# A four-layer residual kernel: the order of the setup, the selection's layout and one PSUM bank

### Which function is being tuned?

```python
K = 2.0 * einsum('hn,hnl->hl', Ct, exp(P)).real        # L0: one 512-tap filter per channel
x = x + mask * (causal_conv(x, K) + x * D[:, None])    # by FFT; mask by the first lengths
y = einsum('bet,bt->be', x, mask2) / length            # L1: a mean per batch and channel
x = x + x * sigmoid(conv5(y, conv_w))[:, :, None]      #     five taps across the channels
lora = lora_B @ lora_A * 0.5                           # L2: quantized weight plus lora
w = quantize(weight + lora, codebook, exp(scale_log)) + lora
x = x + x @ w.T
x = x + einsum('bct,bcd->bdt', x, W[condition])        # L3: a 32 x 32 matrix per batch
```

### What was edited?

The lora product moves behind the transposes of x, which now begin at once; the selection moves behind the filters, its identity is added by GpSimd and no longer by a matmul, and its trip through DRAM is issued among the Hankel loads. The rows of the output, and with them g_hi and g_lo, are ordered batch first. GpSimd writes masked pairs so that the mean's reduction reads neighbours, in four buffers instead of two. Two pairs instead of one are merged after each quantization step. The turned weight and its two parts are made inside the convolution, and the lower matrices g_lo leave it. Group 4 of the last stage gets the bank psX[0].

```diff
-X_BEFORE_SIN_V, X_BEFORE_COEFS = 4, 8
-MERGES = (1, 1, 1)
-CATCH_UP = 12
+X_AT = (4, 6, 12)
+X_EVAC_AT = (1, 4, 6, 10)
+MERGES = (2, 2, 2)
+PARTS = (0, 1, 2)
+TURN_WEFF, LOWER_WEFF = 11, 12
+CATCH_UP = 11
...
-        mtmp = fU[:, :, :, :].rearrange("p k h a -> p k (h a)")
+        mtmp = [fU[:, k, :, :].rearrange("p h a -> p (h a)") for k in range(2)]
+        mtmp += [tV[:, k * H // 2:(k + 1) * H // 2, :].rearrange("p h r -> p (h r)") for k in range(2)]
...
-        o_rows = out.rearrange("(g b) h l -> g h b l", b=GB)
+        o_rows = out.rearrange("(g b) h l -> g (b h) l", b=GB)
...
-        o_banks = (psX[0], psX[1], psA, psB)
+        o_banks = (psX[1], psA, psB, psX[0])
...
-            return max(0, min(g - NB + 1 + max(0, g - CATCH_UP), g - 1))
+            return max(0, min(g - NB + max(0, g - CATCH_UP), g - 1))
+
+        def y_bank(g, step):
+
+            return psX[0] if g == NB else psC[(g + step - (g > NB)) % NB]
...
+                if i == 6:
+                    sp.wait_ge(S["sel_eye"], 1)
+                    sp.dma_start(wsel_dram[:, :], wsel[:, :]).then_inc(S["sel_written"], 16)
+                if i == 9:
+                    sp.wait_ge(S["sel_written"], 16)
...
+            pool.wait_ge(S["sel_sb"], 2)
+            g.tensor_scalar(wsel[:, ::H + 1], wsel[:, ::H + 1], 1.0, None, ALU.add).then_inc(S["sel_eye"], 1)
...
-                    mtmp[:, i % 2, :].rearrange("p (n h b) -> p n h b", h=2, b=GB), pair,
-                    mask2[:, :, :].rearrange("p c (g b) -> p (c g) b", b=GB).unsqueeze(2).to_broadcast([P, NC * NG, 2, GB]),
+                    mtmp[i % 4].rearrange("p (g h b c) -> p c g h b", h=2, b=GB, c=NC), xT[:, :, :, 2 * i:2 * i + 2, :],
+                    mask2[:, :, :].rearrange("p c (g b) -> p c g b", b=GB).unsqueeze(3).to_broadcast([P, NC, NG, 2, GB]),
...
             for g in range(X_EVAC_AT[3], NG):
                 x_evac(g)
+            for t in range(4):
+                delta_evac(t)
             kernels_out(0, psA)
             kernels_out(1, psB)
...
-                a.activation(g_hi[:, :, :].rearrange("p g (d b) -> p g d b", b=GB)[:, :, :, b], wrows[:, :, :], ACT.Copy,
+                a.activation(g_hi[:, :, :].rearrange("p g (b d) -> p g b d", b=GB)[:, :, b, :], wrows[:, :, :], ACT.Copy,
...
+                if i >= LOWER_WEFF:
+                    mt_upper(i - LOWER_WEFF)
...
             dve.wait_ge(S["dlt_ready"], 1)
+            for t in range(4):
+                weff(t)
+            parts = len(PARTS)
             for i in range(merged, NPAIR):
-                if i - merged < 4:
-                    weff(i - merged)
                 merge(i)
-                if i >= REDUCE_LAG:
-                    mean_part(i - REDUCE_LAG)
-                if MATRICES < i <= MATRICES + GB:
-                    matrices_lower(i - MATRICES - 1)
+                mean_part(parts)
+                parts += 1
+                if i >= LOWER_WEFF:
+                    mt_lower(i - LOWER_WEFF)
...
+                if g == 1:
+                    for b in range(GB):
+                        matrices_lower(b)
                 if g + NB < NG:
                     lower(g + NB)
...
             def delta(t):
+                pe.wait_ge(S["in_la"], 16)
+                pe.wait_ge(xt_sb[t], NG // 4)
...
-            delta(0)
-            delta(1)
-            delta(2)
+            for g in range(X_AT[0]):
+                x_transposes(g)
             pe.wait_ge(S["params"], 1)
             param_transpose(3, psA[:, 0:H]).then_inc(S["params_T"], 1)
-            delta(3)
+            for g in range(X_AT[0], X_AT[1]):
+                x_transposes(g)
+            pe.wait_ge(S["lbT_sb"], 1)
             pe.wait_ge(S["params"], 2)
             param_transpose(2, psB[:, 0:H]).then_inc(S["params_T"], 1)
...
-            for g in range(X_BEFORE_COEFS):
+            for g in range(X_AT[1], X_AT[2]):
                 x_transposes(g)
-            pe.wait_ge(S["sel_sb"], 1)
             pe.wait_ge(S["params"], 3)
             param_transpose(0, psX[0][:, 0:H])
             param_transpose(1, psX[0][:, H:2 * H]).then_inc(S["params_T"], 1)
             d_at_zero()
-            for g in range(X_BEFORE_COEFS, NG):
+            for g in range(X_AT[2], NG):
                 x_transposes(g)
+            for t in range(4):
+                delta(t)
...
             for i in range(NPAIR):
-                if i == NPAIR - 1:
-                    weff_transposes(0)
+                if i >= TURN_WEFF and i < TURN_WEFF + NC:
+                    weff_transposes(i - TURN_WEFF)
...
                 if g >= 4:
                     pe.wait_ge(S["o_sb"], g + step - 3)
+                if g == NB - 1:
+                    pe.wait_ge(S["y_sb"], NB + 1)
...
-                pe.wait_ge(S["y_sb"], g - NB + 1)
+                if g > NB:
+                    pe.wait_ge(S["y_sb"], g - NB if g <= 2 * NB else g - NB + 1)
```

More of the change, by code:

```diff
@@ L20 @@
 NB = 4
-X_BEFORE_SIN_V, X_BEFORE_COEFS = 4, 8
-MERGES = (1, 1, 1)
-CATCH_UP = 12
+X_AT = (4, 6, 12)
[4 more added lines that the diff above has]
+CATCH_UP = 11
 UPPER_LAG = 4
-REDUCE_LAG = 2
 MATRICES = 10
@@ L138, in cond_resid_kernel @@
         mt_hi = sb("mt_hi", [P, NC, L], F32R)
-        ivec = spent("ivec", [1, H * H])
         quant = sb("quant", [P, 4, L])
@@ L177, in cond_resid_kernel @@
             "xt_done slot_ready slot_done turned_first turned conv_done conv_used "
-            "nrm_sb init codes_ready weff wT_done mt_hi_sb mt_lo_sb masks own_ready slots_sb masked mean_part warm ivec_ready shifts_ready g_hi_ready g_lo_ready hi_ready lo_ready ymean gsum_ready gmean_ready taps_ready chan gate_th gated y_hi_sb o_sb_act "
+            "nrm_sb init codes_ready weff wT_done mt_hi_sb mt_lo_sb masks own_ready slots_sb masked mean_part warm sel_eye shifts_ready g_hi_ready g_lo_ready hi_ready lo_ready ymean gsum_ready gmean_ready taps_ready chan gate_th gated y_hi_sb o_sb_act "
             "y_done y_sb o_done o_sb").split()}
@@ L221, in _ @@
             sp.dma_start(kpad[:, L:PAD], zpad[:, :]).then_inc(S["pad_written"], 16)
[L223 to L228, removed]
             sp.wait_ge(S["pad_written"], 16)
@@ L236, in _ @@
                 sp.dma_start(hank[:, i % NSLOT, :, :], hankel_rows(i)).then_inc(in_hank[i % NSLOT], 16)
+                if i == 6:
[4 more added lines that the diff above has]
+                    for b in range(GB):
+                        sp.dma_start(wrows[b:P:GB, :, :], bass.AP(wsel_dram, b * H * H, [[H, H], [GB * H * H, NG], [1, H]])
+                                     ).then_inc(S["sel_loaded"], 16)
             for g in range(NG):
@@ L275, in _ @@
             last.then_inc(S["shifts_ready"], 1)
-            link(g.memset(ivec[:, :], 0.0))
-            g.memset(ivec[:, ::H + 1], 1.0).then_inc(S["ivec_ready"], 1)
             link(g.memset(drow[:, :, :], 0.0))
@@ L317, in _ @@
             last.then_inc(S["dlt_ready"], 1)
+            pool.wait_ge(S["sel_sb"], 2)
+            g.tensor_scalar(wsel[:, ::H + 1], wsel[:, ::H + 1], 1.0, None, ALU.add).then_inc(S["sel_eye"], 1)
             for i in range(NPAIR):
                 pool.wait_ge(S["conv_used"], i + 1)
-                if i >= 2:
-                    pool.wait_ge(S["mean_part"], i - 1)
-                pair = xT[:, :, :, 2 * i:2 * i + 2, :].rearrange("p c g h b -> p (c g) h b")
+                if i >= 4:
+                    pool.wait_ge(S["mean_part"], i - 3)
                 g.tensor_tensor(
-                    mtmp[:, i % 2, :].rearrange("p (n h b) -> p n h b", h=2, b=GB), pair,
-                    mask2[:, :, :].rearrange("p c (g b) -> p (c g) b", b=GB).unsqueeze(2).to_broadcast([P, NC * NG, 2, GB]),
+                    mtmp[i % 4].rearrange("p (g h b c) -> p c g h b", h=2, b=GB, c=NC), xT[:, :, :, 2 * i:2 * i + 2, :],
+                    mask2[:, :, :].rearrange("p c (g b) -> p c g b", b=GB).unsqueeze(3).to_broadcast([P, NC, NG, 2, GB]),
                     ALU.mult).then_inc(S["masked"], 1)
@@ L341, in _ @@
             act.dma_start(dcol[:, :], D.rearrange("(o h) -> o h", o=1)).then_inc(S["in_d"], 16)
+            act.dma_start(cwt[:, :], bass.AP(conv_w.tensor, 0, [[0, P], [1, TAPS]])).then_inc(S["in_cw"], 16)
             def x_evac(g):
@@ L362, in _ @@
             a.mul(lbT[:, :], psB[0:R, :], 0.5).then_inc(S["lbT_sb"], 1)
+            for g in range(X_EVAC_AT[0]):
+                x_evac(g)
             act.wait_ge(S["tanh_in"], 1)
             a.activation(pm[:, 7, :], pm[:, 0, :], ACT.Tanh, scale=0.5).then_inc(S["tanh_done"], 1)
-            delta_evac(0)
-            delta_evac(1)
+            for g in range(X_EVAC_AT[0], X_EVAC_AT[1]):
+                x_evac(g)
             act.wait_ge(S["trig_in"], 1)
@@ L369, in _ @@
             a.activation(pm[:, 5, :], pm[:, 4, :], ACT.Sin).then_inc(S["trig_done"], 1)
-            delta_evac(2)
-            delta_evac(3)
-            act.dma_start(cwt[:, :], bass.AP(conv_w.tensor, 0, [[0, P], [1, TAPS]])).then_inc(S["in_cw"], 16)
```

(86 more changed lines are left out.)

### What did one profiled run look like?

The page is one execution under the profiler, slowest core; times in us unless marked ns, Lnnn a source line. Parts: engine busy times, 40 slices in busy tenths (PEclk is TensorE's granted clock), DMA queues, the critical chain, the costliest instruction groups (busy, mean ns, idle before and its releaser), DMA issues.

```text
span 153.7 us, 2090 instructions
## 1 busy us (share of the span) xinstructions
PE 134.8 (88%) x711; PEld 108.9 (71%) x711; DVE 116.6 (76%) x236; ACT 69.5 (45%) x114; POOL 44.4 (29%) x63
## 2 busy tenths in 40 slices
PE   0289999999219999999999859999999999999991
PEld 0132219789119999999999748888888888888890
DVE  0499999299966999999999999946975555564461
ACT  1218526948795651668998371006111122211131
POOL 7952993003000541476777660000000000000000
PEclk9999999968956999999999978999999999999999
DMA  1999773400299966267340000000031212223313
GB/s 11 229 357 389 260 263 79 67 1 4 78 311 272 278 229 220 98 188 260 141 140 0 0 0 0 4 0 0 0 137 68 73 68 80 108 85 137 137 68 137
DMA packets 14588, 19.12 MB, mean 124 GB/s; under 512 B 5571, under 2 KB 5731, under 8 KB 14579
## 3 DMA queue, kind: packets, MB, share of 16 engines
q1 hardware_dynamic: 13020, 18.83, 37.2%
q10 hardware_dynamic: 1558, 0.18, 0.8%
HBM read 14.47 MB, written 4.54 MB: 124 GB/s over the span
## 4 chain that ended last, share of the span: by engine, by line
PE 62%; DVE 25%; ACT 5%; DMA 2%; SPq 1%; issue 1%; ACTq 0%; DVEq 0%
PE psC L922 11%; PE psC L925 10%; PE psC L930 10%; DVE w_in L728 8%; PE psC L833 8%; DVE xT L692 7%; PE psC L824 5%; DVE quant L700 4%; ACT nrm L397 3%; PE psC L910 3%; DVE g_lo L745 3%; PE psX L860 2%; DMA lb<-in_L_cond_lora_B_dram 2%; PE psX L861 2%; DVE quant L724 2%; DVE msk L697 2%
## 5 line engine op out<-in xcount | busy, mean ns | idle before, releaser
L910 PE MATMUL psC<-xT,toep 128*128 128x256 f32 (+3 forms) x256 | 40.8, 323 | 5.3 <-ACT toep L424 5.3
L910 PEld LDWEIGHTS psC<-xT,toep 128*128 128x128 f32 x256 | 38.6, 198 | 7.4 <-issue 5.5
L325 POOL TENSOR_TENSOR fU<-xT,mask 128x512 f32<-128x512 f32 x16 | 24.9, 1553 | 28.0 <-DVE xT L692 15.3
L922 PE MATMUL psC<-mt_hi,x_hi 128*128 128x512 f32 (+1 forms) x68 | 24.8, 409 | 2.2 <-ACT x_hi L404 2.2
L449 ACT ACTIVATE y_hi<-psC,gate 128x512 fp32r<-128x512 f32 (+1 forms) x17 | 11.0, 665 | 34.3 <-PE psC L930 34.1
L792 DVE SCALAR_TENSOR_TENSOR y_lo<-psC,gate,y_hi 128x512 fp32r<-128x512 f32 (+1 forms) x17 | 12.2, 716 | 18.1 <-ACT y_hi L449 18.1
L925 PE MATMUL psC<-mt_lo,x_hi 128*128 128x512 f32 (+1 forms) x68 | 23.5, 383 | 0.0
L427 ACT COPY toep<-hank 128x1024 f32<-128x1024 f32 x15 | 15.8, 1051 | 4.6 <-PE psC L910 2.4
L922 PEld LDWEIGHTS psC<-mt_hi,x_hi 128*128 128x128 f32 x68 | 13.8, 205 | 5.5 <-ACT x_hi L404 2.5
L728 DVE TENSOR_REDUCE w_in<-fU 128x128 f32<-128x512 f32 x16 | 16.8, 1058 | 0.4 <-issue 0.4
L930 PE MATMUL psC<-mt_hi,x_lo 128*128 128x512 f32 (+1 forms) x68 | 17.1, 378 | 0.0
(11 more groups left out here) (217 smaller groups left out, 179.3 us busy)
## 6 DMA issues: line engine op xcount, KB each, us to landing
hank<-kpad SPq DMA_DIRECT2D x16, 512.0 KB, 4.3
xrows<-in_x_dram SPq DMA_DIRECT2D x16, 256.0 KB, 5.1
out_dram<-osb SPq DMA_DIRECT2D x8, 256.0 KB, 2.4
out_dram<-quant SPq DMA_DIRECT2D x8, 256.0 KB, 2.4
w_in<-in_L_cond_weight_dram SPq DMA_DIRECT2D x1, 1024.0 KB, 9.4
wsel_dram<-wsel SPq DMA_DIRECT2D x1, 256.0 KB, 2.9
wrows<-wsel_dram SPq DMA_DIRECT2D x4, 64.0 KB, 2.4
lb<-in_L_cond_lora_B_dram SPq DMA_DIRECT2D x1, 128.0 KB, 3.4
```

Of the source, the lines that this page charges most:

```text
L325: g.tensor_tensor(mtmp[:, i % 2, :].rearrange("p (n h b) -> p n h b", h=2, b=GB), pair, mask2[:, :, :].rearrange("p c (g b) -> p (c g) b", ...
L910: last = m.matmul(psC[i % 4][:, o:o + n], toep[:, i % NSLOT, j, d * P:(d + 1) * P], xh[:, 0:n // GB, :], start=(d == 0), stop=(d == NC - 1 ...
L922: m.matmul(psC[(g + step) % NB][:, part], rows(x_hi, g, c), mt_hi[:, c, part], start=(c == 0), stop=False)
```

### How long did it take before?

| what | before |
|---|---|
| median of three runs | 155.33 us |
| profiled execution: its time, its span | 155.79 us, 153.7 us |
| mean granted TensorE clock | 0.956 |
| TensorE matmul busy | 134.8 us (88%) |
| its 256 convolution matmuls | 40.8 us |
| VectorE busy | 116.6 us (76%) |
| ScalarE busy | 69.5 us (45%) |
| GpSimd busy | 44.4 us (29%) |

### What did the forecast say?

TensorE, running without a gap from 106 us, was taken as the bound; only that stage's start could move, and gains ahead were offset by the g_lo wait, so it stayed near 106. Forecast 155.5 us, 8 in 10 between 151 and 160.

### What happened to the run time?

New time over old: 1.026, so slower.

The changed kernel takes 158.99 us (median; 157.67 to 164.36), the kernel before 154.69 us beside it. The ratio is 1.026, with a 95% interval of 1.019 to 1.033: it is slower, and the interval leaves just open whether by more than 2%. Some executions of every kernel fall in a slower state with a lower granted clock (here 164.36 us, at 0.881); the ratios compare the faster ones and are not quotients of the medians.

The account below looks back on a forecast made before the run.

Parts of the forecast that it names:

- The filters start near 37.5 us, so setup wins nothing.: Setup: coefficients at 24.5 us, then parameters 0.5, D row 1.8, four groups at about 0.7 and lora product 7.5 us.
- The first threshold mask slips from 44.8 to 47 to 49 us.: Setup, VectorE: lora is added to the weight at 38 to 40 instead of 34.39, with 6.7 us of small work following.
- The convolution ends at 87 to 89 us.: Convolution: end against 89.93; VectorE loses four g_lo operations of 1.07 us, gains 4 us; TensorE needs at most 40.8 us.
- Weights and means are ready earlier: some 3 us.: Behind the convolution: weights are ready and means come earlier, winning some 3 us.
- A wait of 3.5 to 5 us for g_lo ahead of group 4.: Last stage: TensorE needs all of g_lo before group 4, and VectorE makes it only after the second lower part.
- So the steady stage begins near 106 us, as before.: Last stage: earlier gains and the g_lo wait leave its start near 106 us, against 105.58 before.
- the low clock behind the wait: Last stage: after the g_lo wait the clock may be low, as in the 5.55 us of the first 16 products.
- the way to slower: Clock halves in the waits ahead of the coefficients and for g_lo, 4 to 5 us in all, giving 160 us.

### Why was the prediction right in its range and short in its sum?

The main cause: TensorE waits 4.1 us, ahead of group 4, for the lower matrices g_lo, which the change moved out of the convolution and behind VectorE's lower parts of groups 0 and 1, and then runs group 4 at the low clock, 4.4 us to the first mix instead of 2.8. The wait stands ahead of group 4, which does not read g_lo. With the wait moved to g_lo's first reader, and all else of the change kept, the kernel took 154.88 us instead of 158.99; with g_lo back in the convolution it took 153.02. The kernel before took 154.69 beside the changed kernel and 155.74 beside these; the ratios to it are 1.026, 0.999 and 0.989. Moving g_lo alone, in the kernel before, made it slower: its four executions took 158.81 to 163.44 us, and those of the kernel before at most 156.74.

The prediction was 155.5 us, most likely no change, with 151 to 160 as its range; 158.99 lies inside, near the upper end.

- *The filters start near 37.5 us, so setup wins nothing.* Right, 36.37 us, but by other terms. TensorE stood idle until the coefficients (GpSimd, 24.6 us) and then ran at a granted clock of 0.50: the D row took 3.5 us and not 1.8. The lora product, which was priced at 7.5 us and at full clock, took 4.3, most likely because it had run at the low clock where it stood before (0.91 us an instruction, 0.54 where it stands now). That the two errors cancel is luck.
- *The first threshold mask slips from 44.8 to 47 to 49 us.* It came at 46.43 us, for the reason given: VectorE adds lora to the weight later.
- *The convolution ends at 87 to 89 us.* The products after it began at 89.36 us, before at 89.93. VectorE's relief is real, the mean's reduction fell from about 1.06 to 0.67 us and g_lo left, but from 70 to 89 us VectorE went from 19.0 to 14.3 us busy and TensorE only from 17.7 to 17.9: it ran the convolution from 44.98 to 87.9 us without a gap, and VectorE waited for it 6.4 us. The saved time became waiting. The reason lies in the kernel before: TensorE had no gap there either (busy for all of 45.35 to 87.71 us), so VectorE's relief could shorten only the wait behind the convolution, and did, from 2.2 to 1.5 us.
- *Weights and means are ready earlier: some 3 us.* From the first of these products to the end of group 3 it was 1.5 us (14.3 against 15.8), and that is the clock: after a wait of 1.5 us instead of 2.2 the first 16 products took 4.00 us instead of 5.55, at a granted clock of 1.00 from 90 to 96 us and not 0.72.
- *A wait of 3.5 to 5 us for g_lo ahead of group 4.* Right: 4.1 us, and for the reason given: VectorE made g_lo behind the lower parts of groups 0 and 1.
- *So the steady stage begins near 106 us, as before.* This step failed. The gains ahead of the wait were 2.1 us (0.6 up to the end of the convolution, 1.5 behind it), where the sum had 4 to 6 (1 to 3 by the end of the convolution, 3 behind it), so TensorE resumed at 107.76 us, 2.2 us behind the 105.58 of before. And the low clock behind the wait was named as a possibility and not put in the sum. It came and cost 1.6 us: with TensorE kept busy through the wait by products of no use, group 4 took 2.8 us to the first mix at a granted clock of 1.00 instead of 4.4. The two, 2.2 and 1.6 us, are the 3.8 us by which VectorE's last copy is later.

The stronger form of this, given as the way to slower, was 160 us, from half clock in both waits; in the trace it came in both, but the faster lora product (3.2 us less) paid for the first (2.6 us in the D row and four groups of x).

The Trainium skill's page "TensorE: Matmul & The Clock Gate", section "What's actually happening", says that the low clock is the array's default and that activity releases it. This case's traces agree: a wait of 4.1 us brought a granted clock of 0.64 over the next 4.7 us, and filling the wait with products kept it at 1.00.

### What carries over to other kernels?

Work moved off a busy stage has to land before its first reader, and the wait has to stand at that reader: here the wait stood ahead of group 4, which does not read g_lo, and cost 4.1 us and the clock; at the first mix it cost 1.4. In the convolution TensorE ran without a gap before the change as after it, so relieving VectorE could win no more than the 2.2 us that TensorE waited behind it, and won 0.7; look for the slack that results (0.9 to 1.5 us a pair) and put work there. Price a wait of TensorE with the slow stretch behind it, here 4.1 and 1.6 us, and price an operation that moves by the clock of the place it moves to, not of the place it leaves.

### What did the runs show of the hardware?

The granted clock of the page does not fit the durations early in the program. In the kernel before, the first six instructions of the lora product took 0.91 us each (5.45 us together) while the page gave 9 tenths or more. In the kernel whose wait for g_lo was filled with products the same eight instructions took 0.90 us each at a granted clock of 0.50, and in the changed kernel 0.54 us (4.29 us together), mostly at the full clock. The timeline and the view by stretches of the filled kernel:

```profile
32.31 7.19 PE L836 MATMUL psC<-la,lbT 64*128 64x512 f32 x8
```

```profile
core 0: us, PE busy (x) PEld busy (x) DVE busy (x) ACT busy (x) POOL busy (x), PEclk, DMA share, GB/s
...
36.00:42.00 6.00, 6.00 (x54) 3.46 (x53) 1.77 (x4) 2.33 (x4) 0.00 (x0) 0.50 0.00 0
```

The trace of the kernel before has a second sign of it. Two instructions that stream one row of 512 columns took 1.7 us from their start to the next instruction's at 17.84 us, and two others of that length (to 16 outputs instead of 64) 0.9 us at 29.62 us, all with 1.00 shown:

```profile
17.84 1.91 PE L861 MATMUL psX<-ivec,ones 1*64 1x512 f32 x2
...
29.62 1.03 PE L844 MATMUL psA<-drow,last_a 1*16 1x512 f32 x2
```

So TensorE was most likely at its lower level early in the kernel before, ahead of the first change of clock in the records; what it was there, no run measures directly. When it rises in setup also differs between executions of the same instructions (the two kernels differ only behind the convolution): from 36 to 42 us the granted clock was 1.00 in the changed kernel and 0.50 here.

Strides made two VectorE operations about half as long again. The mean's reduction of 128 x 512 elements took 1.06 us reading 512 bytes apart (the kernel before with g_lo moved, first line) and 0.67 us reading neighbours (the changed kernel, second line):

```profile
84.38 1.06 DVE L728 TENSOR_REDUCE w_in<-fU 128x128 f32<-128x512 f32 x1
...
86.15 0.67 DVE L706 TENSOR_REDUCE w_in<-tV 128x128 f32<-128x512 f32 x1
```

Four g_lo operations took 4.21 us with elements 16 bytes apart (in the same kernel) and 2.73 us with 32 elements in a row (in the changed kernel). The Trainium skill's page "SBUF — State Buffer", section "Door 1: The DMA port swizzle", says that each access that crosses to a new line of 16 bytes pays a penalty; both pairs of numbers differ in that direction.
